# A fused LSTM and GRU recurrence: tanh(c) ahead of tz, An's product behind the recurrent ones, and a new order of the first loads

## The edit

On ScalarE th, the tanh of c, is issued ahead of tz. On VectorE H is computed ahead of An. On TensorE An's product no longer ends a slot; it stands in the next one, behind the recurrent products and ahead of the x product of r. Wx is loaded from SyncE's queue behind x0, with Wh behind it, and x1 behind the three C matrices; on ScalarE's queue b is first and cond second. x0's transpose and copies come ahead of cond's. The four transposes of the odd x blocks are halved between slots 8 and 9, and their copies are a slot later.

```diff
-                     2 * TG: (4, as_groups(X2_ODD[:, 1:2, :])[:, 0], xT_groups[:, 1]),
-                     2 * TG + 1: (4, as_groups(X2_ODD[:, 2:4, :]), xT_groups[:, 2:4])}
+                     2 * TG + 1: (4, as_groups(X2_ODD[:, 1:2, :])[:, 0], xT_groups[:, 1]),
+                     2 * TG + 2: (4, as_groups(X2_ODD[:, 2:4, :]), xT_groups[:, 2:4])}
...
@@ sync
             sp.dma_start(x0_rows[:, :], x_groups[0]).then_inc(x0_in, 16)
+            sp.dma_start(Wx_sb[:, :], Wx).then_inc(wx_in, 16)
             sp.dma_start(Wh_sb[:, :], Wh).then_inc(wh_in, 16)
-            sp.dma_start(x1_rows[:, :], x_groups[1]).then_inc(x1_in, 16)
             for j, w in enumerate((C_r, C_z, C)):
                 sp.dma_start(gC[:, j, :], w).then_inc(gc_in, 16)
+            sp.dma_start(x1_rows[:, :], x_groups[1]).then_inc(x1_in, 16)
...
@@ scalar
-            act.dma_start(cond_rows[:, :], cond).then_inc(cond_in, 16)
             act.dma_start(b_cols[:, :], b.rearrange("(g d) -> d g", g=NG),
                           allow_slow_non_contiguous=True).then_inc(b_in, 16)
-            act.dma_start(Wx_sb[:, :], Wx).then_inc(wx_in, 16)
+            act.dma_start(cond_rows[:, :], cond).then_inc(cond_in, 16)
...
+            act.wait_ge(xT_ready, 1)
+            nc.scalar.mul(X2[:, 0:P], x0T_ps[:, 0:P], 2.0).then_inc(x2_ready, 1)
+            nc.scalar.mul(X4[:, :], x0T_ps[:, 0:P], 4.0).then_inc(x4_ready, 1)
             act.wait_ge(condT_ps_ready, 1)
...
-            act.wait_ge(xT_ready, 1)
-            nc.scalar.mul(X2[:, 0:P], x0T_ps[:, 0:P], 2.0).then_inc(x2_ready, 1)
-            nc.scalar.mul(X4[:, :], x0T_ps[:, 0:P], 4.0).then_inc(x4_ready, 1)
...
+                if t < T:
+
+                    act.wait_ge(c_ready, t + 2)
+                    nc.scalar.activation(th[:, t % 2, :], gates[:, (t + 1) % 2, L:L + N], ACT.Tanh,
+                                         scale=0.5).then_inc(th_ready, 1)
                 if g >= 1:
 
                     act.wait_ge(z_pre, g + 1)
                     nc.scalar.activation(tz[:, g % 2, :], z_cols(g), ACT.Tanh, scale=0.25).then_inc(z_ready, 1)
                 if t < T:
-
-                    act.wait_ge(c_ready, t + 2)
-                    nc.scalar.activation(th[:, t % 2, :], gates[:, (t + 1) % 2, L:L + N], ACT.Tanh,
-                                         scale=0.5).then_inc(th_ready, 1)
...
@@ vector
-                if g >= 1:
-
-                    dve.wait_ge(z_ready, g + 1)
-                    stt(An[:, gb_, :], tz[:, gb_, :], -1.0, g_cols(g - 1), ALU.add, ALU.mult).then_inc(an_ready, 1)
                 if t < T:
 
                     dve.wait_ge(th_ready, t + 1)
                     stt(H[:, hc:hc + N], gate_o[:, b_, :], 1.0, th[:, b_, :],
                         ALU.add, ALU.mult).then_inc(h_ready, 1)
+                if g >= 1:
+
+                    dve.wait_ge(z_ready, g + 1)
+                    stt(An[:, gb_, :], tz[:, gb_, :], -1.0, g_cols(g - 1), ALU.add, ALU.mult).then_inc(an_ready, 1)
...
@@ tensor: x0's transpose now stands ahead of cond's; then, in slot(t)
                 if g >= 0:
                     if g == 0:
                         pe.wait_ge(gw_in, 48)
-                    pe.wait_ge(x1_ready, g + 1)
                     if g % 2 == 0:
                         pe.wait_ge(r_seeded, g // 2 + 1)
+                    if g >= 2:
+                        pe.wait_ge(an_ready, g)
+                        mm(r_cols(g), gU_r_neg[:, :], An[:, (g - 1) % 2, :])
+                    pe.wait_ge(x1_ready, g + 1)
                     gru_x(g, 0)
...
                 if t == 2 * TG:
                     pe.wait_ge(x2_late, 2)
-                    x_transpose(1, (0, 1, 2, 3)).then_inc(xT_ready, 1)
+                    x_transpose(1, (0, 1))
+                if t == 2 * TG + 1:
+                    x_transpose(1, (2, 3)).then_inc(xT_ready, 1)
...
                     mm(hh_cols(g), gU_half[:, :], RH[:, g % 2, :]).then_inc(hh_pre, 1)
-                if 1 <= g < T - 1:
-                    pe.wait_ge(an_ready, g + 1)
-                    mm(r_cols(g + 1), gU_r_neg[:, :], An[:, g % 2, :])
```

More of the change, by code:

```diff
@@ L558, in _ @@
             keep_busy(r_ps[1], 2)
-            pe.wait_ge(cond_in, 16)
-            pe.wait_ge(ident_ready, 1)
-            mm_first(cond_ps[:, 0:N], cond_rows[:, :], ident[0:N, 0:N]).then_inc(condT_ps_ready, 1)
             keep_busy(r_ps[1], 1)
             pe.wait_ge(x0_in, 16)
+            pe.wait_ge(ident_ready, 1)
             mm_first(x0T_ps[:, 0:P], x0_rows[:, :], ident[:, :]).then_inc(xT_ready, 1)
-            keep_busy(r_ps[1], 2).then_inc(opened, 1)
+            keep_busy(r_ps[1], 1)
+            pe.wait_ge(cond_in, 16)
+            mm_first(cond_ps[:, 0:N], cond_rows[:, :], ident[0:N, 0:N]).then_inc(condT_ps_ready, 1)
+            keep_busy(r_ps[1], 1).then_inc(opened, 1)
             pe.wait_ge(first_seeded, NG + 1)
```

## What the kernel has to compute

```python
# LSTM, one step (i, f, o: sigmoid; g: tanh; h starts as cond, c as zero)
a = x[:, t] @ Wx + b + h @ Wh
c = f * c + i * g
h = o * tanh(c)
x1[:, t] = x[:, t] + h
# GRU, one step (state starts as zero; vz, vr, vh come from cond @ C_z, C_r, C)
z = sigmoid(x1[:, t] @ W_z + g @ U_z + vz)
r = sigmoid(x1[:, t] @ W_r + g @ U_r + vr)
hh = tanh(x1[:, t] @ W + (r * g) @ U + vh)
g = (1 - z) * g + z * hh
out[:, t] = x1[:, t] + g
```

## Where the time went without the edit

| what | value |
|---|---|
| time, median of three runs | 75.92 us |
| the profiled execution: own time, span | 75.68 us, 73.8 us |
| PE busy | 65.5 us, 89% of the span |
| DVE and ACT busy | 44.1 us each, 60% |
| chain that ended last: PE, DMA, ACT | 79%, 6%, 4% |
| Wx load in that chain: start, length | 1.62 us, 4.63 us (it landed at 6.25) |
| first recurrent products of slots 0 and 1 (PEld) | 6.82 us, 8.77 us |
| granted clock of TensorE, all but the last slice | 9 tenths or more |

### Its profile

How to read it: one execution, slowest core, us unless ns; L and a number is a source line. 1 busy time by engine, 2 the same in 40 slices (tenths; PEclk the granted TensorE clock), 3 DMA queues, 4 the chain that set the end, 5 groups by cost and what they waited for, 6 DMA issues and landing times.

```text
span 73.8 us, 4031 instructions
## 1 busy us (share of the span) xinstructions
PE 65.5 (89%) x1662; PEld 56.8 (77%) x1662; DVE 44.1 (60%) x251; ACT 44.1 (60%) x245; POOL 13.1 (18%) x46
## 2 busy tenths in 40 slices
PE   5985897999999799999999999999999999779720
PEld 2335797988998799999999999889988998777310
DVE  1053657667776786676677667666766676666410
ACT  0750765687758775787578757875787575754300
POOL 4859110111111111111111111111111111111000
PEclk9999999999999999999999999999999999999995
DMA  0397720000000000001001100100010001000001
GB/s 5 71 328 205 264 107 0 0 9 4 13 0 0 9 0 9 0 0 44 0 0 44 36 9 0 42 11 0 9 34 11 0 0 35 9 0 9 19 16 36
DMA packets 3626, 2.56 MB, mean 35 GB/s; under 512 B 873, under 2 KB 3209, under 8 KB 3609
## 3 DMA queue, kind: packets, MB, share of 16 engines
q1 hardware_dynamic: 2760, 1.97, 8.8%
q10 hardware_dynamic: 720, 0.28, 1.4%
q0 software_dynamic: 128, 0.07, 0.3%
HBM read 1.79 MB, written 0.52 MB: 31 GB/s over the span
## 4 chain that ended last, share of the span: by engine, by line
PE 79%; DMA 6%; ACT 4%; issue 3%; DVE 2%; ACTq 1%
PE hz_ps L500 26%; PE lstm_ps L500 24%; PE r_ps L500 16%; PE o_ps L500 7%; DMA Wx_sb<-in_L_cond_Wx_dram 6%; ACT tz L351 3%; PE y_ps L500 2%; PE y_ps L515 2%; PE y_ps L507 1%; ACTq L289 1%; ACTq L288 1%; DVE y_rows L489 0%; ACT gates L330 0%; ACT th L355 0%; DVE vu L394 0%
## 5 line engine op out<-in xcount | busy, mean ns | idle before, releaser
L280 POOL TENSOR_TENSOR X<-X,H 128x32 f32<-128x32 f32 x32 | 8.1, 254 | 52.2 <-DVE H L394 52.2
L500 PE MATMUL hz_ps<-X,gW 128*64 128x32 f32 x256 | 13.0, 223 | 0.0
L500 PE MATMUL lstm_ps<-H,Wh_sb 128*64 128x32 f32 x248 | 12.6, 223 | 0.2 <-DVE H L394 0.2
L372 ACT ACTIVATE hh<-hz_ps 128x32 f32<-128x32 f32 x32 | 6.3, 197 | 10.7 <-PE hz_ps L500 10.7
L500 PEld LDWEIGHTS hz_ps<-RH,gU_half 128*64 128x64 f32 x124 | 7.0, 135 | 7.2 <-DVE RH L394 4.8
L394 DVE SCALAR_TENSOR_TENSOR Pz<-tz,hh 128x32 f32<-128x32 f32 x32 | 6.1, 192 | 10.7 <-ACT hh L372 10.6
L500 PE MATMUL hz_ps<-RH,gU_half 128*64 128x32 f32 x124 | 9.6, 226 | 2.6 <-ACT tz L351 1.5
L330 ACT ACTIVATE gates<-lstm_ps 128x96 f32<-128x96 f32 x32 | 8.0, 250 | 5.0 <-PE lstm_ps L500 4.8
L500 PEld LDWEIGHTS hz_ps<-X,gW 128*64 128x64 f32 x256 | 10.3, 138 | 0.0
L500 PEld LDWEIGHTS lstm_ps<-H,Wh_sb 128*64 128x64 f32 x248 | 9.8, 136 | 0.5 <-issue 0.5
L394 DVE SCALAR_TENSOR_TENSOR vu<-gates 128x64 f32<-128x64 f32 x32 | 7.2, 225 | 4.4 <-ACT gates L330 1.4
(11 more groups left out here) (89 smaller groups left out, 136.2 us busy)
## 6 DMA issues: line engine op xcount, KB each, us to landing
x_rows<-in_x_dram SPq DMA_DIRECT2D x1, 512.0 KB, 3.6
out_dram<-y_rows SPq DMA_DIRECT2D x8, 64.0 KB
Wh_sb<-in_L_cond_Wh_dram SPq DMA_DIRECT2D x1, 256.0 KB, 4.0
Wx_sb<-in_L_cond_Wx_dram ACTq DMA_DIRECT2D x1, 256.0 KB, 4.6
x_rows<-in_x_dram SPq DMA_DIRECT2D x2, 64.0 KB
gC<-in_L_cond_C_r_dram SPq DMA_DIRECT2D x1, 64.0 KB, 3.3
gC<-in_L_cond_C_z_dram SPq DMA_DIRECT2D x1, 64.0 KB, 3.1
gC<-in_L_cond_C_dram SPq DMA_DIRECT2D x1, 64.0 KB, 4.0
```

The source lines that it names most:

```text
L280: nc.gpsimd.tensor_tensor(X1[:, c:c + N], X2[:, g * N:(g + 1) * N], H[:, hc:hc + N], ALU.add).then_inc(x1_ready, 1)
L372: nc.scalar.activation(hh[:, g % 2, :], hh_cols(g), ACT.Tanh, scale=0.5).then_inc(hh_ready, 1)
L500: last = nc.tensor.matmul(out_[c:c + STRIP], lhsT[:, c:c + STRIP], rhs, start=False, stop=False, skip_group_check=True)
```

## Measured

New time over old: 1.0366, so slower.

The changed kernel takes 78.66 us (median of four runs, 78.15 to 79.14) against 75.88 us before: 1.0366 times as long, 95% interval 1.0297 to 1.0435. The profiled execution took 78.80 us with a span of 76.6 us, 2.8 us more than the 73.8 of before. In what follows a median takes in all runs of a kernel, and a ratio leaves out those that lie over 1.5% above its fastest.

The account below looks back on a forecast made before the run. The prediction took a loop of waits, not TensorE's work, to set each slot. From 75.92 us it added 0.6 and 2.1 and took off 0.8 and 0.1, giving 77.7; it took 77.6 us, range 76.2 to 78.4.

Parts of the forecast that it names:

- the longer loop of waits: In the recurrence, th ahead of tz outweighs An's product moved away: some 30 slots at +0.02 us cost 0.6 us.
- the earlier loads: At the start, Wx lands a microsecond earlier on one queue, partly held back by other loads: 0.8 us gained.
- A loop of waits sets the slot, not TensorE's work: In steady state a slot takes 1.88 us with or without fillers on TensorE, so waits set it.
- hh and the seeds behind it would move 0.17 us towards the gates: On ScalarE, later seeds delay gates: fourteen times 0.09 and six times 0.14 us, 2.1 us on the loop.
- Halved transposes would give 0.1 us: In slot 8, which took 1.99 us, halving the transposes gives back 0.1 us.
- The way to the other side that the prediction named: ScalarE's slack hides the later seeds, leaving 0.02 per slot and the earlier start: 75.6 us; faster by over 0.2% had 0.16.

## Afterwards

### Why the direction was right and the loss was larger than forecast

The prediction said slower, 77.6 us with a range of 76.2 to 78.4; it was 78.66 against 75.88, beyond that range. The main cause of the measured outcome is the reordered recurrence: by itself, with the old loads, it takes 79.20 us against 75.94. It costs in two ways, and the larger is the one by which ScalarE's seeds (the biases that it writes into PSUM ahead of the products), unchanged in themselves, came to stand in the way of the next slot's gates. A slot here is one step of both recurrences, told from the first recurrent weight load on. With these seeds moved behind `gate_o`, the changed kernel took 77.23 us instead of 78.66.

Two terms of the sum failed by their size: the longer loop of waits, put at a loss of 0.6 us, cost 1.16, and the earlier loads, put at a gain of 0.8 us, gave 0.46 in the profile. That is 0.9 of the 1.1 us by which the forecast rise of 1.68 us was too small.

- **A loop of waits sets the slot, not TensorE's work.** Right. TensorE was busy 54.47 us of the recurrent stretch before and 55.22 after, at the full granted clock, while the stretch grew from 56.79 to 59.85 us. The Trainium skill ("Trainium Kernel Development and Optimization", "Performance Expectations") calls matmul busy time a bad metric for how close a kernel is to its roofline, as matmuls are pipelined. This trace agrees as far as it goes: TensorE was busy for 89% of the span before, and the order of the waits still moved a slot from 1.88 to 2.08 us.
- **th ahead of tz would delay RH's product, and An's product out of the way would nearly make up for it: 0.02 us a slot, 0.6 us in all.** Right in kind, and this is the first term that was mis-sized, at about half: the eight slots in which nothing else waits took 1.92 to 1.93 us instead of 1.88, about 0.04 each, 1.16 us over 28 slots. tz came 0.13 us behind th (0.12 was forecast), and the gates started 0.61 us into the slot instead of 0.59, so that th, freed from tz, still started 1.39 us into it as before. These 0.02 come from TensorE: in the three kernels with both halves of the reordering the last products that the gates wait for (H by `Wh_g`) are 0.32 us long in the trace, in the four other kernels 0.29, with the gates at 0.59 to 0.60 in nearly all slots. Why these products are longer there is not shown. Two kernels show that both halves matter. With tz put back ahead of th, slots took 2.00 us, as tz now starts 0.12 later and th behind it; with An's product put back at the end of the slot they took 2.08.
- **hh and the seeds behind it would move 0.17 us towards the gates and hold them 0.09 us after each seed_r and 0.14 after each seed_lstm: 2.1 us.** Right in mechanism, and close in size. Slots behind seed_r took 0.08 more than those behind none, slots behind seed_lstm 0.15; over slots 3 to 30 that, with 0.16 us from y copies that the prediction did not have, is 2.17 us (56.07 less 28 times 1.925). Moving the seeds took the 2.17 away and exposed 0.76 us of y copies on VectorE (six slots at 0.13), net 1.41 us of trace and 1.43 us of time. The forecast let a ScalarE call start 0.09 us before the end of the one ahead of it. Behind the seeds it was 0.07 us (38.61 + 0.21 - 38.75) and 0.08 (40.46 + 0.49 - 40.87). The Trainium skill ("ScalarE: Activation LUTs", "What ACT_TABLE_LOAD costs") gives an overlap of about 93 ns for back-to-back activations. The traces agree for the tanh calls: th started 0.10 us after the start of a tz of 0.20 before, and tz 0.13 after that of a th of 0.23 in the changed kernel.
- **The earlier loads would give 0.8 us.** This step failed by size: 0.46 us in the profile. The loads did come earlier, with Wx in use at 4.82 us instead of 6.25, but the first x products started at 5.91 (6.33 before) although their x block was ready at 5.29. In TensorE's list cond's transpose and fillers (a pair of 0.41 us) stood between. The prediction followed the loads and not that list; a list with the x products ahead of these was not tried. Nor is the gain the same in each execution: in the profiles of five kernels with this load order the first recurrent products of slot 1 came at 7.95 to 9.90 us, where the kernel before has 8.77. With loads, startup order and halved transposes alone the kernel took 75.38 us against 75.94, ratio 0.9911 (0.9878 to 0.9945); less the 0.11 us of slot 8, that puts the loads at about 0.45 us in the median.
- **Halved transposes would give 0.1 us.** Right: slot 8 took 1.88 us instead of 1.99 in that same kernel.
- **Not in the prediction:** slot 2 became 0.16 us shorter (1.89 instead of 2.05) and the end behind slot 31 0.2 us longer.

The sum as measured in the profiles: 1.16 + 2.17 - 0.46 - 0.11 - 0.16 + 0.2 = 2.8 us, the difference of the spans.

The way to the other side that the prediction named, that ScalarE's slack would hide the later seeds, did not come about: moving them changed the time by 1.43 us.

### What to carry to other kernels

When two recurrences share in-order engines, a call that is moved ahead by a few hundredths must be followed through every list: here th was let go 0.02 us sooner behind its input (0.04 us instead of 0.06), tz came some 0.2 later, and work that had fitted in a gap before (the seeds, the y copy) came to stand ahead of calls that are waited for. Put such filler work where the engine has nothing urgent next, and check its place again whenever a neighbour moves. For a load that comes earlier, look at what stands ahead of its consumer in the consumer's own list before counting the gain.

### What had not been expected

The new load order made the time less even: ten runs of the kernel with that part alone lay between 74.78 and 75.94 us, where thirteen of the kernel before, on the same chip, lay between 75.65 and 76.16, and four of the kernel with the reordered recurrence alone between 79.04 and 79.29. Two profiles with the same load order, of the changed kernel and of that part alone, show x0, Wx and Wh first used at 4.25, 4.82 and 5.57 us in one and at 4.46, 5.22 and 5.90 in the other. The landing is not all of it. In the changed kernel with its seeds moved, Wx and Wh were first used later still, at 5.41 and 6.20, and yet the first x products started at 5.79, ahead of the 5.91 and 6.29 of those two. From the start of cond's transpose to these products it took 0.47 us there and 0.59 and 0.78 in the other two, for the same instructions, and the profile gives a granted clock of 1.00 in all three. What makes the landing and these products vary was not tried.
